# Cross attention scores: one float32 product against three float32r products of split operands

**Trace summary.** The page is one execution under the profiler, slowest core; times in us unless marked ns, Lnnn a source line. Parts: engine busy times, 40 slices in busy tenths (PEclk is TensorE's granted clock), DMA queues, the critical chain, the costliest instruction groups (busy, mean ns, idle before and its releaser), DMA issues. The chain is left out here.

```text
span 2674.4 us, 82963 instructions
## 1 busy us (share of the span) xinstructions
PE 2617.1 (98%) x31070; PEld 2169.4 (81%) x31070; DVE 1692.5 (63%) x3543; ACT 1461.9 (55%) x3844; POOL 1319.0 (49%) x1729
## 2 busy tenths in 40 slices
PE   8998999999999999998899999999999999999997
PEld 6886788888888888887788888888888888888885
DVE  4664555455444555545577777777777777777765
ACT  4333443433344333334677666766677666766672
POOL 3452222221111222213577777777777777777764
PEclk9998999999999999999999999999999999999998
DMA  5452221111221111112211111111111111111100
GB/s 162 131 168 93 80 79 63 63 63 63 71 70 63 63 63 63 63 59 67 55 44 40 59 50 50 50 35 50 50 50 37 59 50 50 50 35 50 50 25 32
DMA packets 117402, 168.35 MB, mean 63 GB/s; under 512 B 27728, under 2 KB 50768, under 8 KB 116944
## 3 DMA queue, kind: packets, MB, share of 16 engines
q1 hardware_dynamic: 117328, 167.40, 19.6%
HBM read 118.08 MB, written 49.28 MB: 63 GB/s over the span
## 5 line engine op out<-in xcount | busy, mean ns | idle before, releaser
L1408 ACT ACTIVATE stage<-bank,b_shift,b_q_inv 128x121 f32<-128x121 f32 x1024 | 451.7, 467 | 66.0 <-DVE b_shift L1566 66.0
L381 POOL TENSOR_TENSOR a_kv_prev<-a_kv_sum,a_own_head 128x132 f32<-128x132 f32 x128 | 54.5, 447 | 704.2 <-DVE a_kv_sum L514 516.8
L1281 POOL TENSOR_TENSOR stage<-stage,b_inv 128x484 f32<-128x484 f32 x256 | 259.4, 1023 | 288.7 <-DVE b_inv L1575 288.4
L1419 ACT ACTIVATE b_pt<-bank 121x512 f32<-121x512 f32 x256 | 139.7, 601 | 191.7 <-PE bank L1604 191.7
L1408 ACT ACTIVATION_READ_ACCUMULATOR stage<-bank,b_shift,b_q_inv 128x1 f32 x1024 | 223.6, 218 | 0.0
L1561 DVE TENSOR_REDUCE b_top<-bank 128x4 f32<-128x484 f32 x256 | 168.5, 658 | 72.2 <-PE bank L1624 72.2
L1299 POOL TENSOR_TENSOR b_q_inv<-b_q_sum,half 128x16 f32<-128x16 f32 x64 | 213.5, 3336 | 0.0
L216 PE MATMUL bank<-wo_hi,b_ot_hi 128*128 128x512 f32 x512 | 212.9, 416 | 0.0
L216 PE MATMUL bank<-b_wq_hi,xt_hi 128*128 128x512 f32 x512 | 212.7, 415 | 0.1
L520 DVE TENSOR_TENSOR a_phi_q<-a_pos,a_expo 128x512 f32<-128x512 f32 x64 | 44.3, 693 | 249.9 <-ACT a_expo L415 249.9
L216 PE MATMUL bank<-wo_hi,b_ot_lo 128*128 128x512 f32 x512 | 201.8, 394 | 0.0
(11 more groups left out here) (209 smaller groups left out, 7513.0 us busy)
## 6 DMA issues: line engine op xcount, KB each, us to landing
x_t<-in_x_cols SPq DMA_DIRECT2D x64, 256.0 KB, 2.7
x_in<-in_x SPq DMA_DIRECT2D x64, 256.0 KB, 3.1
a_x_res<-in_x SPq DMA_DIRECT2D x64, 256.0 KB, 3.4
x_scratch<-a_x_out SPq DMA_DIRECT2D x64, 256.0 KB, 2.0
x_in<-x_scratch SPq DMA_DIRECT2D x64, 256.0 KB, 2.8
b_x_res<-x_scratch SPq DMA_DIRECT2D x64, 256.0 KB, 2.9
out<-b_y_out SPq DMA_DIRECT2D x64, 256.0 KB, 2.0
values_scratch<-c_v SPq DMA_DIRECT2D x15, 512.0 KB, 2.8
```

The costliest lines, as they stand in the source:

```text
L381: pool.tensor_tensor(kv_prev[:, 2 * j:2 * j + 2].rearrange("p g (h c) -> p g h c", h=HP), kv_sum[:, j].unsqueeze(2).broadcast_to([P, 2, HP ...
L1281: pool.tensor_tensor(prob[:, t.pair, slots, 0:KEYS], prob[:, t.pair, slots, 0:KEYS], inv[:, t.pair, slots].unsqueeze(2).broadcast_to([P, 4 ...
L1408: act.activation(prob[:, t.pair, n, 0:KEYS], heads.bank(t, f"sim{g}")[:, (n - 4 * g) * KPAD:(n - 4 * g) * KPAD + KEYS], ACT.Exp, bias=shif ...
L1419: act.activation(pt[0:KEYS, 4 * j:4 * j + 4], tr.bank(t, f"pt{j}")[0:KEYS, :].rearrange("p (h c) -> p h c", h=4), ACT.Copy).then_inc(pt_do ...
```

**Starting point.**

| what | value |
|---|---|
| time, median of 3 runs | 2675.79 us (2675.48 to 2676.71) |
| profiled execution, its own time | 2676.44 us |
| its span in the trace | 2674.4 us |
| PE, busy | 2617.1 us (98%) |
| PEld, busy | 2169.4 us (81%) |
| DVE, busy | 1692.5 us (63%) |
| ACT, busy | 1461.9 us (55%) |
| POOL, busy | 1319.0 us (49%) |
| granted clock, mean | 0.992 |

**Computes.**

```python
x = x + linear_attention(layernorm(x))           # 16 heads of 32
x = x + cross_attention(layernorm(x), ctx)       # 16 heads of 64
x = x + ffn(layernorm(x))                        # quantised 512 x 512

def cross_attention(x, ctx):
    xn = layer_norm(x) * g_norm
    q = xn @ Wq                                  # 512 -> 16 heads x 64
    k, v = split(ctx @ Wkv)                      # 120 keys, and one null key and value
    q = l2norm(q) * q_scale
    k = l2norm(k) * k_scale
    attn = softmax(einsum('bhid,bhjd->bhij', q, k) * 8)
    out = einsum('bhij,bhjd->bhid', attn, v) @ Wout
    return layer_norm(out) * g_out
```

**Modification.** The queries and the keys are split into float32r halves: ScalarE writes the high half where it wrote the copy, and VectorE subtracts it from the source for the low half (two instructions per tile for the queries, two per batch for the keys). For each pair of heads there are six matmuls instead of two: high x high, high x low, low x high, each for the upper and the lower row half. The bank of a query transpose and the stage of the keys are now released by VectorE's subtraction. The halves of the attention output no longer have SBUF tensors of their own but lie in `wp_hi`, a weight of the second phase that is not read any more; a few small tensors are declared in another order.

```diff
--- before.py
+++ after.py
@@ -1085,15 +1085,18 @@
     q_inv = sb("b_q_inv", [P, 4, HEADS])
     q_raw = sb("b_q_raw", [P, 2, 512])
     q_sq = sb("b_q_sq", [P, 512])
-    qt = sb("b_qt", [P, IT, P])
+    qt_hi = sb("b_qt_hi", [P, IT, P], F32R)
     kt_stage = sb("b_kt_stage", [P, IT, KPAD])
-    kt = sb("b_kt", [P, IT, KPAD])
+    kt_hi = sb("b_kt_hi", [P, IT, KPAD], F32R)
     v_stage = sb("b_v_stage", [P, INNER])
     g_row = sb("b_g_row", [P, E])
     b_row = sb("b_b_row", [P, E])
     v_own = sb("b_v_own", [P, HEADS, D2])
     pt = sb("b_pt", [P, HEADS, P])
-    ot_hi, ot_lo = sb("b_ot_hi", [P, IT, P], F32R), sb("b_ot_lo", [P, IT, P], F32R)
+    qt_lo, kt_lo = sb("b_qt_lo", [P, IT, P], F32R), sb("b_kt_lo", [P, IT, KPAD], F32R)
+    top = sb("b_top", [P, HEADS])
+    shift = sb("b_shift", [P, 2, HEADS])
+    ot_hi, ot_lo = (shared["wp_hi"][:, 2 * i:2 * i + 2].rearrange("p a (b c) -> p (a b) c", c=P) for i in range(2))
     x_res = sb("b_x_res", [P, 2, E])
     o_norm = sb("b_o_norm", [P, E])
     x2 = sb("b_x2", [P, 2, E])
@@ -1103,8 +1106,6 @@
     xdt_hi, xdt_lo = sb("b_xdt_hi", [P, KT, P], F32R), sb("b_xdt_lo", [P, KT, P], F32R)
     x2_bias = sb("b_x2_bias", [P, 2, E])
     y_out = sb("b_y_out", [P, 2, E])
-    top = sb("b_top", [P, HEADS])
-    shift = sb("b_shift", [P, 2, HEADS])
     total = sb("b_total", [P, 2, HEADS])
     inv = sb("b_inv", [P, 2, HEADS])
     o_moments = sb("b_o_moments", [P, 2])
@@ -1125,8 +1126,8 @@
     stats_done, moments_done, pow_step, rstd_done, xn_done = sem("b_stats_done"), sem("b_moments_done"), sem("b_pow_step"), sem("b_rstd_done"), sem("b_xn_done")
     xt_hi_done, xt_lo_done = sem("b_xt_hi_done"), sem("b_xt_lo_done")
     q_sq_done, q_raw_done, q_sum_done, q_floor_done, q_inv_done = sem("b_q_sq_done"), sem("b_q_raw_done"), sem("b_q_sum_done"), sem("b_q_floor_done"), sem("b_q_inv_done")
-    qt_done, v_own_done = sem("b_qt_done"), sem("b_v_own_done")
-    kt_done = sem("b_kt_done")
+    qt_hi_done, qt_lo_done, v_own_done = sem("b_qt_hi_done"), sem("b_qt_lo_done"), sem("b_v_own_done")
+    kt_hi_done, kt_lo_done = sem("b_kt_hi_done"), sem("b_kt_lo_done")
     top_done, shift_done, exp_done, inv_done, prob_done = sem("b_top_done"), sem("b_shift_done"), sem("b_exp_done"), sem("b_inv_done"), sem("b_prob_done")
     pt_done, ot_hi_done, ot_lo_done = sem("b_pt_done"), sem("b_ot_hi_done"), sem("b_ot_lo_done")
     o_stats_done, o_moments_done, o_var_done, o_rstd_done, o_norm_done = sem("b_o_stats_done"), sem("b_o_moments_done"), sem("b_o_var_done"), sem("b_o_rstd_done"), sem("b_o_norm_done")
@@ -1137,7 +1138,7 @@
 
 
     tr = Ring(linear["yt_banks"], sem("b_tr_full"), [
-        ("xd", LF, xdt_lo_done, 1, 1), ("qt0", LT, qt_done, 2, 1), ("qt1", LT, qt_done, 2, 2), ("pt0", LA, pt_done, 4, 1),
+        ("xd", LF, xdt_lo_done, 1, 1), ("qt0", LT, qt_lo_done, 2, 1), ("qt1", LT, qt_lo_done, 2, 2), ("pt0", LA, pt_done, 4, 1),
         ("pt1", LA, pt_done, 4, 2), ("pt2", LA, pt_done, 4, 3), ("pt3", LA, pt_done, 4, 4), ("xt", LX, xt_lo_done, 1, 1)])
     proj = Ring(linear["out_banks"], sem("b_proj_full"), [
         ("out", LO, o_norm_done, 1, 1), ("ffn", LF, y_done, 1, 1), ("q0", LQ, q_raw_done, 2, 1), ("q1", LQ, q_raw_done, 2, 2)])
@@ -1210,7 +1211,7 @@
                         sp.wait_ge(stored[p], 16 * NTILES // 2)
 
         def load_context(t):
-            sp.wait_ge(kt_done, t.batch(2))
+            sp.wait_ge(kt_lo_done, t.batch(2))
             sp.wait_ge(v_own_done, t.batch(2))
             load_keys_values(t.batch())
 
@@ -1381,7 +1382,7 @@
                 if t.after(1):
                     act.wait_ge(heads.full, heads.filled(t - 1, "sim3"))
                 for j in range(2):
-                    act.activation(kt[:, 4 * j:4 * j + 4], kt_stage[:, 4 * j:4 * j + 4], ACT.Copy).then_inc(kt_done, 1)
+                    act.activation(kt_hi[:, 4 * j:4 * j + 4], kt_stage[:, 4 * j:4 * j + 4], ACT.Copy).then_inc(kt_hi_done, 1)
             query(s - LQ, 0)
             out_t(s - LA, 0)
             out_t(s - LA, 1)
@@ -1437,7 +1438,7 @@
             act.wait_ge(tr.full, tr.filled(t, f"qt{j}"))
             if t.after(1):
                 act.wait_ge(heads.full, heads.filled(t - 1, f"sim{2 * j + 1}"))
-            act.activation(qt[:, 4 * j:4 * j + 4], tr.bank(t, f"qt{j}")[:].rearrange("p (i c) -> p i c", i=4), ACT.Copy).then_inc(qt_done, 1)
+            act.activation(qt_hi[:, 4 * j:4 * j + 4], tr.bank(t, f"qt{j}")[:].rearrange("p (i c) -> p i c", i=4), ACT.Copy).then_inc(qt_hi_done, 1)
 
         def out_t(t, j):
             if not t.exists():
@@ -1484,7 +1485,9 @@
             if last_stats:
                 input_low(s - LF)
             reciprocals(s - LS, 0)
+            query_low(s - LT, 0)
             reciprocals(s - LS, 1)
+            query_low(s - LT, 1)
             t = s - LO
             if t.exists():
                 dve.wait_ge(proj.full, proj.filled(t, "out"))
@@ -1530,6 +1533,12 @@
                     dve.wait_ge(stored[t.pair], t.halves(16))
                 dve.tensor_tensor(y_out[:, t.pair], proj.bank(t, "ffn")[:], x2_bias[:, t.pair], ALU.add).then_inc(y_done, 1)
             reciprocals(s - LS, 3)
+            t = s - LS + 1
+            if t.exists() and t.chunk == 0:
+                for j in range(2):
+                    dve.wait_ge(kt_hi_done, t.batch(2, j + 1))
+                    dve.tensor_tensor(kt_lo[:, 4 * j:4 * j + 4], kt_stage[:, 4 * j:4 * j + 4], kt_hi[:, 4 * j:4 * j + 4].bitcast(F32),
+                                      ALU.subtract).then_inc(kt_lo_done, 1)
             squares(s - LQ, 0)
             out_low(s - LA, 0)
             out_low(s - LA, 1)
@@ -1550,6 +1559,14 @@
                 return
             dve.wait_ge(xdt_hi_done, t.count(1, 1))
             dve.tensor_tensor(xdt_lo[:], tr.bank(t, "xd")[:].rearrange("p (k c) -> p k c", k=KT), xdt_hi[:].bitcast(F32), ALU.subtract).then_inc(xdt_lo_done, 1)
+
+        def query_low(t, j):
+
+            if not t.exists():
+                return
+            dve.wait_ge(qt_hi_done, t.count(2, j + 1))
+            dve.tensor_tensor(qt_lo[:, 4 * j:4 * j + 4], tr.bank(t, f"qt{j}")[:].rearrange("p (i c) -> p i c", i=4),
+                              qt_hi[:, 4 * j:4 * j + 4].bitcast(F32), ALU.subtract).then_inc(qt_lo_done, 1)
 
         def largest(t, g):
 
@@ -1611,19 +1628,21 @@
             if t.base is None and t.off == 0:
                 pe.wait_ge(linear["y_done"], 2 * NTILES)
                 pe.wait_ge(linear["kv_sum_done"], 2 * NTILES)
-            pe.wait_ge(kt_done, t.batch(2, 2))
-            pe.wait_ge(qt_done, t.count(2, 2))
+            pe.wait_ge(kt_lo_done, t.batch(2, 2))
+            pe.wait_ge(qt_lo_done, t.count(2, 2))
             for half in range(2):
                 names = (f"sim{2 * half}", f"sim{2 * half + 1}")
                 for name in names:
                     wait_for(pe, heads.released(t, name))
                 for k in range(4):
                     i = 4 * half + k
-                    for side, name in enumerate(names):
-                        rows = slice(D2 * side, D2 * side + D2)
-                        last = pe.matmul(heads.bank(t, name)[:, k * KPAD:(k + 1) * KPAD], qt[rows, i, :], kt[rows, i, :], start=True, stop=True)
-                        if k == 3:
-                            last.then_inc(heads.full, 1)
+                    for n, (q, key) in enumerate(((qt_hi, kt_hi), (qt_hi, kt_lo), (qt_lo, kt_hi))):
+                        for side, name in enumerate(names):
+                            rows = slice(D2 * side, D2 * side + D2)
+                            last = pe.matmul(heads.bank(t, name)[:, k * KPAD:(k + 1) * KPAD], q[rows, i, :], key[rows, i, :],
+                                             start=(n == 0), stop=(n == 2))
+                            if k == 3 and n == 2:
+                                last.then_inc(heads.full, 1)
 
         def probs_t(t, j):
             if not t.exists():
@@ -1751,6 +1770,7 @@
                   "b_small": keep("b_small", [P, 6]), "g_in": keep("g_in", [P, KT]), "b_rstd": keep("b_rstd", [P, 2, 1])}
         w_hi, w_lo = [None] * 4, [None] * 4
         w_hi[3], w_lo[3] = keep("wp_hi", [P, KT, E], F32R), keep("wp_lo", [P, KT, E], F32R)
+        shared["wp_hi"] = w_hi[3]
         shared["x_in"], shared["x_t"] = keep("x_in", [P, 2, E]), keep("x_t", [P, 2, KT, P])
         shared["xt_hi"], shared["xt_lo"] = keep("xt_hi", [P, 2, KT, P], F32R), keep("xt_lo", [P, 2, KT, P], F32R)
         cross = {}
```

**Outcome.** The kernel now needs 2.0% more time.

| | before | after |
|---|---|---|
| time, median | 2675.64 us (4 runs) | 2731.39 us (2728.72 to 2734.4, 4 runs) |
| ratio | | 1.0205, 95% interval 1.0192 to 1.0218 |
| profiled execution, its own time | 2676.44 us | 2728.72 us |
| span in the trace | 2674.4 us | 2726.9 us |
| DVE, busy | 1692.5 us | 1772.0 us |

The change makes the kernel 55.75 us slower, 0.87 us for each of 64 tiles. That is the forecast direction, but not a quarter of the forecast 239 us.

What follows compares the result with a forecast made beforehand. TensorE was taken to bound cross attention: 96 float32r products at 60 ns, 5.8 us, against 1.98 us removed gave 3.8 us more per tile, 64 x 3.8 = 243 us more, so 2915 us, range 2770 to 2980.

Steps and rivals of the forecast that it cites:

- TensorE bounds this phase and every microsecond of it counts: Cross attention: TensorE busy 100 us of 100 at clock 1.00, VectorE 76; TensorE's change per tile counts 64 times.
- the change removes 32 products and adds 96: Scores, per tile: 32 float32 products taking 1.98 us, 62 ns apiece, give way to 96 float32r ones of the same size.
- the weight loads keep each float32r product near 60 ns: Scores: each product's load of 128 weight columns lasts 190 ns in both types; 96 x 60 ns = 5.8 us per tile.
- streaming alone gives a lower bound of 2770 us: Scores: if only streaming counted, a float32r pair costs about 52 + 20 ns, 48 x 72 = 3.5 us, ending near 2770 us.
- float32r products whose row halves do not overlap would cost far more: Scores: if float32r halves did not overlap, 96 x 110 ns = 10.6 us per tile, ending near 3220 us.
- a pair of float32r products might be short enough to change nothing: Scores: a pair fits in 40 ns, 48 x 40 = 1.9 us, time stays at 2675 us; chance of same 0.03.
- VectorE's subtractions fit beside it: VectorE: two 128x512 subtractions per tile, about 0.7 us each, and two per batch for keys; the longer tile holds them.
- moving the output halves costs nothing: Attention output: the new place of the output halves moves nothing in the time.

**Why the direction was right and the size four times too large.**

The main cause: the change puts 48 float32r products per tile in the place of 16 float32 ones. TensorE holds 59 ns for each of the former and 124 ns for each of the latter, so the scores take 2.83 us instead of 1.98 us, and TensorE, busy without a gap in the steady part of this phase, passes on 64 x 0.85 = 54 us of the 55.75 us measured. With one float32 product per head put back, and all the rest of the change kept, the kernel took 2678.01 us, as before the change (ratio 1.0006, 0.9997 to 1.0016).

Point by point:

- **That TensorE bounds this phase and every microsecond of it counts.** Right. PE stayed busy for 100 us of 100 in both traces, and the difference in the score stretch alone gives 54 of the 55.75 us.
- **That the change removes 32 products and adds 96.** This is the step that failed. The 32 were records of the trace, and a float32 product makes two; the code issues 16 per tile (two halves, four pairs, two sides), and 48 after the change. With the same 16 calls per tile, float32r left 1024 records and float32 2048. Carried through with the right count, the sum would have been 48 x 60 ns = 2.88 us against 1.98 us, 64 x 0.90 = 58 us more, 2733 us. The range had its lower end at 2770 us by the same doubled count, so the measured 2731 us fell under it.
- **That the weight loads keep each float32r product near 60 ns.** The price was right, 56 to 59 ns, and the runs show that the weight columns set it: with 60 streamed columns instead of 122 the pace stayed at 56 ns from start to start; with 32 weight columns instead of 128 it fell to 29 ns. There was luck in taking the figure from the 62 ns of a float32 record: with the float32 products of one row half together a record took 85 ns (171 ns a product), while float32r stayed at 56 ns, so the two types do not go by the same limit everywhere.
- **That streaming alone gives a lower bound of 2770 us, read from durations.** The reading was not sound. It took 0.9 ns a column from records of 122 and 33 columns, which had 128 and 32 weight columns too, and a float32r record of 60 columns is as long as one of 122 (0.28 us): at these widths the weight columns move the duration (0.23 us with 32 of them). With the right count, 24 pairs at 72 ns, the branch would have given 1.7 us and a kernel 16 us faster than before, so it was no bound.
- **That float32r products whose row halves do not overlap would cost far more.** No such cost showed. With the three products of a head together in one row half the kernel took 2732.88 us, against 2731.39 us in turn. The overlap is there (29 ns a product with narrow weights is under the 55 ns that its 122 columns take at the 0.45 ns a column of the 512-column products), but behind 128 weight columns it is not seen.
- **That a pair of float32r products might be short enough to change nothing.** It was not. By the right count 24 pairs would have had to fit in 1.98 us, 82 ns each; a pair took 118 ns.
- **That VectorE's subtractions fit beside it.** Right for this kernel: with all of them kept and one float32 product per head the time was that of before. It is near its end, though. With one float32r product per head kept (high half times high half), the score stretch was 1.04 us and the kernel took 2630.37 us, where the shorter stretch alone would have given 2617. In some steps a set of transposes ran 0.3 us longer, until the subtraction gave its bank back; over all steps it came to 0.21 us each.
- **That moving the output halves costs nothing.** Right: the kernel with one float32 product per head kept the new place too, and took the time of before.

The exchange is a loss for a simple reason. A float32 product costs 2 x 62 ns here, near the price of two loads of 128 weight columns at the float32r pace; whether loads pace it was not tested. The split form brings three loads at 56 to 59 ns, and its streams win nothing back, since at 122 columns they are hidden behind the loads. In the projections the split form streams 512 columns per load, and a product starts every 0.23 us with its load hidden: nothing read there carries over to the scores.

The Trainium skill, on its page "TensorE: Matmul & The Clock Gate", section "LDWEIGHTS (loading the stationary operand)", says that a load's time goes by its columns and not by its rows. The traces agree: 190 ns in the record for 128 columns with 64 rows or 128 rows, 137 ns for 64 columns, 107 ns for 32. The same page, section "The mechanism", says in its list of what overlaps that loads overlap with running matmuls only when the row group differs; earlier in the section it also lets a load go ahead into a background weight buffer. By the row groups alone, three products in a row in one half should have been slower than halves in turn; the measurement, 2732.88 against 2731.39 us, shows no such cost, and decides.

What stays open: why a float32 product in one half alone takes 171 ns, and whether the weight columns cost time in the load itself or in the product, which writes one row for each of them. And the pace of 56 ns for 128 weight columns is no law for every shape: in the second phase float32 products with 32 rows and 128 weight columns leave their records, each with a load of its own, faster, by this line of the PE timeline of the kernel after (32 records in 1.17 us, the last some 0.28 of it, so 29 ns a record and 58 ns a product):

```profile
709.87 1.17 PE L609 MATMUL bank<-a_phi_qt,a_phi_kt 32*128 32x128 f32 x32
```

**What to carry to other kernels.**

Before multiplying a count from a trace, set it against the loops of the code: a float32 matmul leaves two records and two loads, a float32r one leaves one. Cost small matmuls by their start-to-start pace in a packed stretch, not by the duration of a record, and ask first how many weight columns are loaded for how many streamed ones: with 128 loaded and 122 streamed, three split products (about 3 x 59 ns) lose to one float32 product (124 ns) whose row halves are taken in turn, and are about even with one in a single half (171 ns). When the release of a buffer is moved to another engine, look at how much time lies between the release and the need; here VectorE was done 0.57 us before the transposes began in the kernel after, and too late in some steps once TensorE had 1.8 us less to do.

**What the runs showed of the hardware that was not expected.**

- Streaming 60 columns instead of 122 behind the same loads made the kernel 80 us slower: in the step shown the granted clock was 0.65 on average over the 4.9 us right behind a 2.8 us stretch in which PE counted as fully busy, and it fell to 0.50, the 1.2 GHz level, for about 3 us in each of nine steps sampled between 1500 and 2350 us. Less work in the array can cost more time. With narrow weights and 122 streamed columns the stretch was shorter and no such loss was seen (2654.97 us).
- For float32 products of 64 rows, taking the row halves in turn is worth 47 ns a product (171 to 124 ns); for float32r products of the same shape it is worth nothing, 56 ns either way.
- The Trainium skill, on its page "FP8 and Floating Point Precision", section "TensorE Precision Notes", says that true float32 makes four passes through the array. Worked out from that and from the 0.45 ns a column of the 512-column products of this kernel, 122 columns alone would take 4 x 55 = 220 ns, an estimate; with float32 products in one half alone the trace shows 171 ns each, so the measured pace is the one to use.
